# A two-layer graph network on eight cores: first norm's scale and offset folded into the q/k/v weights, four weight loads, products that begin with the high halves, and a new order of calls

## The chip, the cores and the metric

One Trainium2 chip, all 8 cores. Each core runs the same program on its own sixteen graphs of the 128 and nothing is exchanged. The time is that of the device, in microseconds (us), for the slowest core. A core has a matrix engine (TensorE, PE in the profile), a vector engine (VectorE, DVE), a scalar engine (ScalarE, ACT), GpSimd (POOL), and SyncE (SP), which here issues all transfers. Each takes its own instructions in order and waits on semaphores for the others.

## The reference

`x` is (128, 64, 256) in fp32, `adj` (128, 64, 64) in integers. First comes one attention block with a residual, a norm and an MLP:

```
nx = layernorm(x) * ln1_g + ln1_b
q, k, v = nx @ wq + bq, nx @ wk + bk, nx @ wv + bv        # 8 heads of 32
bias = where(adj > 0, 0.1 * adj * adj, -inf)
x1 = x + (softmax(q k^T / sqrt(32) + bias) v) @ wo + bo
x2 = x1 + gelu((layernorm(x1) * ln2_g + ln2_b) @ w1 + b1) @ w2 + b2    # 256 -> 1024 -> 256
```

Then two layers of a second network ("net 1"), each with one head of width 128:

```
a = softmax(mask(q k^T / sqrt(128)))
x = layernorm(x + (a x) @ Wc^T) * ln_g + ln_b
```

## The kernel before

A core's 1024 rows (sixteen graphs of 64) are cut into four **chains** of 256 rows, that is, two tiles of 128 rows, or four graphs. Every stage is a Python function of the chain `g`: `a_*` is attention, `m_*` the MLP, `l_*` net 1. Each engine's program is a list of such calls, written out by hand; that list alone sets the order on the engine, and semaphores tie the lists together. An engine can't pass a call that waits.

All large products are made in three parts for precision. Each operand is kept as a high half (rounded by ACT to a shorter format, `fp32r`) and a low half (what the rounding left, computed by DVE or POOL). `product` adds high x high, low x high and high x low in one PSUM bank: three records per block of 128 x 128 x 256. This needs, for every activation, a turn (transpose) on PE, a high half and a low half.

The start of chain `g` in attention, by engine:

- SP loads x of the chain, the column vectors (`cols`: norm scales, biases), the weights q and k in one load, v and o in one load, adj, then w1 and row vectors.
- DVE takes statistics (`a_norm`, `norm_join`; L1089, L1098). POOL takes the root of the variance (L904, L908) and centres and scales the rows into `x_hat` (L916, `a_normalise`).
- PE turns `x_hat` (L294, `a_turn`). ACT reads the bank, multiplies by `ln1_g` and adds `ln1_b`, which lie along partitions now (`a_full`, L636), and writes `x_norm`; then it makes the high half (`a_hi`, L626) and DVE the low half (`a_lo`, L1109).
- PE makes q and k (`a_qk`), v (`a_v`), then scores per tile (`a_scores`, L362). ACT and DVE spread k into blocks (`a_k`, L661 and L1125). DVE adds the edge bias, takes the maximum, subtracts it; ACT takes the exp; DVE sums and inverts; POOL scales; PE turns the probabilities (`a_turn_p`, L373), multiplies with v (`a_values`, L386) and by wo (`a_out`).
- The second norm follows, with a turn of its own (`m_turn`), then four `m_up` with gelu on ACT, then `m_down`. Net 1 has `l_turn`, `l_qk`, `l_xw`, `l_scores` (L449), `l_turn_p` (L458) and `l_mix` (L467), twice.

Every product record has line L286 in the profile, every turn of rows L294. `warm_up` (L312) multiplies the identity by itself; nothing reads the result. `fold_bv` (L319) makes bv times wo on PE, which DVE adds to `bo`. PSUM has 8 banks, two per chain, used in turn by that chain's jobs. DVE also makes edge terms from adj (`edge_terms`, L1078 to L1085).

The beginning of the lists before: PE `warm_up(14), a_turn(0), warm_up(6), fold_bv, a_turn(1), a_qk(0, 0), a_qk(0, 1), a_qk(1, 0), ...`; ACT `a_full(0), a_hi(0), split_qk, split_v, a_full(1), a_hi(1), ...`; DVE `a_norm(0), norm_join(0), a_lo(0), a_norm(1), norm_join(1), zero_k, zero_k, scale_biases, split_qk, split_v, edge_terms(0), ...`.

Of the kernel before, what the change touches and what calls it, by code (L numbers as in the profile page):

```python
# [55 lines left out]
def gnn_kernel(nc, x, adj, columns, row_vectors, wqkvo, w1, w2, w_net1, out):  # L56
    D = x.shape[1]
# [16 lines left out]
    with ExitStack() as ctx:
# [204 lines left out]
        def _(pe):  # L279
            mm = nc.tensor.matmul  # L280

            def product(dst, lhs, rhs, terms):

                parts = [(t, a, b) for t in terms for a, b in ((0, 0), (1, 0), (0, 1))]
                for n, (t, a, b) in enumerate(parts):
                    last = mm(dst, lhs(t, a), rhs(t, b), start=(n == 0), stop=(n == len(parts) - 1))  # L286
                return last
# [1169 lines left out]
```

## Time and profile before

| | us |
|---|---|
| median of 3 runs (lowest, highest) | 165.33 (165.22, 165.91) |
| the profiled execution's own time | 165.21 |
| its span, slowest core (core 6) | 163.3 |
| span of the fastest core | 162.1 |
| PE busy, share of the span | 143.7, 88% |
| ACT busy | 108.3, 66% |
| DVE busy | 101.0, 62% |
| POOL busy | 87.6, 54% |
| read from memory, written | 6.30 MB, 1.05 MB |

The span runs from the first to the last instruction of a core; the execution's own time has what lies around it as well. An engine that is busy for a small share can still be the one that all wait for during a stage. A line of the profile names the line of the kernel, the engine, the operation, what it writes and reads, and its duration; matmuls overlap, so their spacing and not their duration is the pace.

### The profile page before, as it was taken

To read this page: it belongs to the slowest core of one execution; us is meant where nothing else is said; L and a number is where in the kernel's file an instruction comes from. 1 tells how busy PE (TensorE), PEld (TensorE's weight loads), DVE (VectorE), ACT (ScalarE), POOL (GpSimd) and SP (SyncE) were. 2 spreads that over 40 slices of the span, in tenths; PEclk is the share of its full clock that TensorE was granted. 3 is DMA by queue.
4 is the path that set the end of the run, shared out by engine and by line. 5 is a ranking of instruction groups with operands and counts; after the bars stand their busy time and mean duration, and the time that the engine had idled before them with its cause. 6 is when DMAs were issued, how large, how long until landed. Compare 5 with 4: busy or idle time off the path is not lost.

```text
span 163.3 us, 3309 instructions; the slowest of 8 cores (162.1 to 163.3 us)
## 1 busy us (share of the span) xinstructions
PE 143.7 (88%) x1212; PEld 131.8 (81%) x1212; DVE 101.0 (62%) x256; ACT 108.3 (66%) x251; POOL 87.6 (54%) x124
## 2 busy tenths in 40 slices
PE   6961999999996996999999999999999999999600
PEld 6951998599774895999999999999999899988300
DVE  0249699699999973853264051123657794786694
ACT  3070769997987899976264356999582679877500
POOL 8737049085968695399959904103305320229961
PEclk9997589999999999999999999999999999999985
DMA  4989352000000016000000000000000000000113
GB/s 117 233 230 325 123 178 86 0 4 6 0 0 4 0 16 245 0 0 4 0 0 4 0 0 0 4 2 0 2 4 0 0 4 0 0 0 4 64 64 128
DMA packets 4303, 7.56 MB, mean 46 GB/s; under 512 B 1472, under 2 KB 3520, under 8 KB 3904
## 3 DMA queue, kind: packets, MB, share of 16 engines
q1 hardware_dynamic: 4288, 7.35, 14.6%
q8 instruction: 10, 0.16, 0.4%
q14 instruction: 5, 0.04, 0.1%
HBM read 6.30 MB, written 1.05 MB: 45 GB/s over the span
## 4 chain that ended last, share of the span: by engine, by line
PE 68%; DVE 15%; ACT 7%; POOL 4%; issue 3%; DVEq 0%; POOLq 0%; ACTq 0%
PE bank L286 50%; PE bank L294 4%; PE bank L467 4%; PE bank L312 4%; DVE kT L1125 2%; POOL scratch L916 2%; PE bank L362 2%; PE bank L449 2%; DVE st L1089 2%; DVE scratch L1138 2%; ACT L703 2%; DVE share L1152 2%; DVE res L1234 1%; ACT scratch L636 1%; DVE top L1142 1%
## 5 line engine op out<-in xcount | busy, mean ns | idle before, releaser
L944 POOL TENSOR_TENSOR hT_lo<-scratch,hT_hi 128x512 fp32r<-128x512 f32 x8 | 10.4, 1296 | 24.3 <-ACT hT_hi L709 24.3
L904 POOL TENSOR_SCALAR rstd<-mv 128x2 f32<-128x2 f32 x16 | 4.1, 258 | 31.4 <-DVE mv L1098 31.0
L286 PE MATMUL bank<-xT_hi,w_hi 128*128 128x256 f32 x64 | 18.7, 292 | 1.3 <-ACT scratch L703 1.3
L703 ACT ACTIVATE scratch<-bank,cols 128x256 f32<-128x256 f32 x32 | 13.4, 471 | 8.1 <-DVE hT_lo L1188 4.1
L286 PE MATMUL bank<-w_hi,hT_hi 128*128 128x256 f32 x64 | 18.6, 291 | 0.0
L286 PE MATMUL bank<-w_lo,hT_hi 128*128 128x256 f32 x64 | 18.1, 283 | 0.0
L286 PE MATMUL bank<-xT_lo,w_hi 128*128 128x256 f32 x64 | 18.1, 283 | 0.0
L286 PE MATMUL bank<-w_hi,hT_lo 128*128 128x256 f32 x64 | 18.1, 283 | 0.0
L286 PE MATMUL bank<-xT_hi,w_lo 128*128 128x256 f32 x64 | 18.1, 283 | 0.0
L1089 DVE BATCH_NORM_STATS2 st<-res 128x6 f32<-128x256 f32 x32 | 11.8, 417 | 4.4 <-DMA res<-x 4.1
L286 PEld LDWEIGHTS bank<-xT_hi,w_hi 128*128 128x128 f32 x64 | 12.2, 191 | 1.8 <-issue 1.7
L1104 DVE TENSOR_TENSOR xT_lo<-bank,xT_hi 128x512 fp32r<-128x512 f32 x12 | 8.2, 682 | 8.3 <-ACT xT_hi L716 6.3
L286 PEld LDWEIGHTS bank<-w_hi,hT_hi 128*128 128x128 f32 x64 | 12.2, 191 | 0.2
L286 PEld LDWEIGHTS bank<-w_hi,hT_lo 128*128 128x128 f32 x64 | 12.3, 192 | 0.0
L286 PEld LDWEIGHTS bank<-xT_hi,w_lo 128*128 128x128 f32 x64 | 12.3, 192 | 0.0
L286 PEld LDWEIGHTS bank<-w_lo,hT_hi 128*128 128x128 f32 x64 | 12.3, 192 | 0.0
L286 PEld LDWEIGHTS bank<-xT_lo,w_hi 128*128 128x128 f32 x64 | 12.2, 191 | 0.0
L908 POOL TENSOR_TENSOR rstd<-rstd,minus_half 128x2 f32<-128x2 f32 x16 | 11.7, 730 | 0.5
L742 ACT ACTIVATE le<-scratch,ltop 64x64 f32<-64x64 f32 x32 | 11.1, 346 | 1.2 <-DVE ltop L1209 0.9
L938 POOL TENSOR_TENSOR scratch<-scratch,share 128x512 f32<-128x512 f32 x8 | 9.1, 1140 | 5.1 <-DVE share L1156 5.1
L636 ACT ACTIVATE scratch<-bank,cols 128x256 f32<-128x256 f32 x8 | 4.1, 558 | 11.7 <-PE bank L294 11.5
L920 POOL TENSOR_TENSOR res<-res,rows 128x512 f32<-128x512 f32 x8 | 10.7, 1337 | 0.1
(117 smaller groups left out, 498.7 us busy)
## 6 DMA issues: line engine op xcount, KB each, us to landing
res<-x SPq DMA_DIRECT2D x4, 256.0 KB, 8.6
raw_a<-w_qkvo SPq DMA_DIRECT2D x2, 512.0 KB, 7.1
raw_b<-w SPq DMA_DIRECT2D x1, 1024.0 KB, 13.5
raw_a<-w SPq DMA_DIRECT2D x1, 1024.0 KB, 6.2
raw_b<-w_net SPq DMA_DIRECT2D x1, 1024.0 KB, 5.6
out<-res SPq DMA_DIRECT2D x8, 128.0 KB, 1.8
rows<-row_vectors SPq DMA_DIRECT2D x1, 768.0 KB, 12.0
scratch<-adj SPq DMA_DIRECT2D x1, 256.0 KB, 11.8
```

Of the source, the lines that this page charges most:

```text
L286: last = mm(dst, lhs(t, a), rhs(t, b), start=(n == 0), stop=(n == len(parts) - 1))
L294: last = nc.tensor.transpose(dst[:, c * ROWS + t * P:c * ROWS + (t + 1) * P], src[:, t, c * P:(c + 1) * P], ident[:])
L312: mm(bank[7][:, 0:P], ident[:], ident[:], start=True, stop=True)
L467: last = mm(dst[:, t * D:(t + 1) * D], lpT[g][:, t], lxw[g][:, t], start=True, stop=True)
L703: last = nc.scalar.activation(hf[g][:, k % 2, at], src[:, at], ACT.Gelu, bias=col["b1"][:, f:f + 1])
L742: last = nc.scalar.activation(le[at, g, t, at], ls[g][at, t], ACT.Exp, bias=ltop[at, g, t:t + 1], accum_out=lshare[at, g, t:t + 1])
L908: nc.gpsimd.tensor_tensor(rstd[:, g], rstd[:, g], minus_half[:], ALU.pow).then_inc(rstd_ready[g], 1)
L920: nc.gpsimd.tensor_tensor(res[:, g], res[:, g], row.rearrange("p (t d) -> p t d", t=1) .to_broadcast([P, TILES, D]), ALU.add).then_inc(don ...
L938: nc.gpsimd.tensor_tensor(e, e, spread(share[:, g, t]), ALU.mult).then_inc(p_ready[g], 1)
L944: nc.gpsimd.tensor_tensor(h[1], hf[g][:, k % 2], h[0].bitcast(F32), ALU.subtract)\
L1089: last = nc.vector.bn_stats(st[:, g, t], res[:, g, t])
L1104: tt(dst, src, hi.bitcast(F32), ALU.subtract).then_inc(is_drained(g, job), 1)
```

## The change

1. **Fold.** The scale `ln1_g` is multiplied into the weights q, k and v as they are split into halves, and `ln1_b` times each weight is made on PE in one-column products (`fold_b`) and added to the bias columns by DVE (`add_b`). `a_full` goes; the high and low halves of the turned rows are read straight from the PSUM bank. The centring of the first norm moves from POOL to DVE (`a_hat`), without a negated mean.
2. **Loads.** q, k, v and o are loaded separately, o behind x of chain 2. x and adj are laid out by partition ahead of the run, so that a partition's part is one piece of 2 KB in each load (before: pieces of 1 KB for x and 256 B for adj).
3. **Products** make all high x high records and those with the weights' low half first, over all terms, wait for the activation's low half only then, and add the rest. The count of records is the same.
4. **Order.** The lists of all engines are new. `warm_up` has 9 products instead of 20. Chain 3 mostly goes ahead of chain 2.

```diff
+            def load_w(n):
+                sp.dma_start(raw_a[:, n * each:(n + 1) * each], wqkvo[:, n * each:(n + 1) * each])\
+                    .then_inc(qkvo_loaded[n], 16)
             sp.dma_start(res[:, 0], x_v[0]).then_inc(x_loaded[0], 16)
             sp.dma_start(cols[:], columns).then_inc(cols_loaded, 16)
-            sp.dma_start(raw_a[:, 0:qk], wqkvo[:, 0:qk]).then_inc(qk_loaded, 16)
+            load_w(0)
+            load_w(1)
+            load_w(2)
             sp.dma_start(res[:, 1], x_v[1]).then_inc(x_loaded[1], 16)
-            sp.dma_start(raw_a[:, qk:], wqkvo[:, qk:]).then_inc(vo_loaded, 16)
-            sp.dma_start(adj_in.rearrange("p g t k -> p (g t) k"), adj_v).then_inc(adj_loaded, 16)
+            sp.dma_start(adj_in.rearrange("p g t k -> p (g t k)"), adj).then_inc(adj_loaded, 16)
             sp.dma_start(res[:, 2], x_v[2]).then_inc(x_loaded[2], 16)
+            load_w(3)
             sp.dma_start(res[:, 3], x_v[3]).then_inc(x_loaded[3], 16)
...
-            def product(dst, lhs, rhs, terms):
-                parts = [(t, a, b) for t in terms for a, b in ((0, 0), (1, 0), (0, 1))]
-                for n, (t, a, b) in enumerate(parts):
-                    last = mm(dst, lhs(t, a), rhs(t, b), start=(n == 0), stop=(n == len(parts) - 1))
+            def product(dst, lhs, rhs, terms, x_first, lo_wait=None):
+                known = ((0, 0), (0, 1)) if x_first else ((0, 0), (1, 0))
+                late = (1, 0) if x_first else (0, 1)
+                for n, t in enumerate(terms):
+                    for a, b in known:
+                        mm(dst, lhs(t, a), rhs(t, b), start=(n == 0 and b + a == 0), stop=False)
+                if lo_wait:
+                    lo_wait()
+                for n, t in enumerate(terms):
+                    last = mm(dst, lhs(t, late[0]), rhs(t, late[1]), start=False, stop=(n == len(terms) - 1))
                 return last
...
+            def fold_b(w):
+                if w == 0:
+                    pe.wait_ge(cols_loaded, 16)
+                pe.wait_ge(qkvo_loaded[w], 16)
+                for o in range(DC):
+                    for c in range(DC):
+                        last = mm(FOLD_BANKS[w][:, o:o + 1], raw_qkvo[:, w, c, o * P:(o + 1) * P],
+                                  col["ln1_b"][:, c:c + 1], start=(c == 0), stop=(c == DC - 1))
+                last.then_inc(folded, 1)
...
+            warm_up(9)
+            fold_b(0)
             a_turn(0)
+            fold_b(1)
+            a_qk(0, 0)
+            fold_b(2)
+            a_qk(0, 1)
+            a_v(0)
...
+            def split_w(w):
+                act.wait_ge(qkvo_loaded[w], 16)
+                for c in range(DC):
+                    last = nc.scalar.activation(w_qkvo[0][:, w, c], raw_qkvo[:, w, c], ACT.Identity,
+                                                scale=col["ln1_g"][:, c:c + 1])
+                last.then_inc(w_hi, 1)
...
-            a_full(0)
+            split_w(0)
             a_hi(0)
-            split_qk()
-            split_v()
-            a_full(1)
-            a_hi(1)
...
+            def a_hat(g):
+                dve.wait_ge(rstd_ready[g], 2)
+                for t in range(TILES):
+                    ts(x_hat[g][:, t], res[:, g, t], mv[:, g, t, 0:1], rstd[:, g, t:t + 1], ALU.subtract, ALU.mult)\
+                        .then_inc(hat_ready[g], 1)
```

The new lists, as far as the MLP:

- PE: `warm_up(9), fold_b(0), a_turn(0), fold_b(1), a_qk(0,0), fold_b(2), a_qk(0,1), a_v(0), fold_bv, a_turn(1), a_scores(0,0), a_scores(0,1), a_qk(1,0), a_qk(1,1), a_turn(3), a_v(1), a_turn(2), a_qk(3,0), a_qk(3,1), a_scores(1,0), a_scores(1,1), a_v(3), a_turn_p(0,0), a_turn_p(0,1), a_qk(2,0), a_values(0), a_qk(2,1), a_scores(3,0), a_out(0), a_turn_p(1,0), a_turn_p(1,1), a_v(2), a_scores(2,0), a_values(1), a_scores(2,1), m_turn(0), a_out(1), a_scores(3,1), m_up(0,0), m_up(0,1), m_up(0,2), a_turn_p(3,0), m_turn(1), m_up(0,3), a_turn_p(2,0), m_up(1,0), m_up(1,1), a_turn_p(3,1), m_up(1,2), a_values(3), m_up(1,3), a_turn_p(2,1), a_out(3), a_values(2), m_down(0,0), m_down(0,1), a_out(2), m_down(1,0), ...`
- DVE: `zero_k(0,0), zero_k(0,1), a_norm(0), norm_join(0), a_hat(0), scale_biases, split_w(0), add_b(0), a_lo(0), split_w(1), add_b(1), split_w(2), a_norm(1), add_b(2), edge_terms(0), norm_join(1), a_k(0), a_norm(2), a_hat(1), a_norm(3), edge_terms(1), split_o, edge_terms(2), norm_join(3), edge_terms(3), a_lo(1), a_add(0,0), norm_join(2), a_max(0,0), a_add(0,1), a_hat(3), a_shift(0,0), a_max(0,1), add_bv, a_hat(2), a_shift(0,1), a_lo(3), a_k(1), ...`
- ACT: `split_w(0), a_hi(0), split_w(1), split_w(2), a_q(0), a_k(0), split_o, a_v(0), a_hi(1), split_1(0), split_1(1), a_q(1), split_1(2), a_hi(3), a_k(1), a_hi(2), a_exp(0,0), ...`, and later `m_gelu(0,0), m_gelu(0,1), split_l(1), a_copy_p(3,0), a_exp(3,1), m_hi(1), a_exp(2,1), m_gelu(1,0), ...`, where the order before was `m_gelu(0,0), a_copy_p(2,1), a_copy_p(3,0), a_exp(3,1), m_gelu(0,1), a_hi_o(2), m_gelu(0,2), ...`
- POOL: `zero_v(0), zero_k(1,0), zero_k(1,1), zero_v(1), a_root(0), a_root(1), zero_le, a_root(3), split_1(0), a_root(2), a_add_bo(1), ...`

## Rows read from the trace of the kernel before

**Rows 1.** The page: busy us, share of the span, instructions of each engine.
```profile
PE 143.7 (88%) x1212; PEld 131.8 (81%) x1212; DVE 101.0 (62%) x256; ACT 108.3 (66%) x251; POOL 87.6 (54%) x124
```

**Rows 2.** The chain that ended last, first 26 us: start, us, what.
```profile
7.84 0.67 PE bank L294 x4
8.60 1.03 ACT scratch L636 x2
...
13.53 2.13 POOL scratch L916 x2
...
15.70 1.12 PE bank L294 x4
16.82 9.17 PE bank L286 x60
```

**Rows 3.** Timeline of several engines: start, us, instruction, [idle before, releaser].
```profile
5.72 0.71 POOL L908 TENSOR_TENSOR rstd<-rstd,minus_half 128x2 f32<-128x2 f32 x1
...
10.32 0.69 DVE L1109 TENSOR_TENSOR xT_lo<-scratch,xT_hi 128x512 fp32r<-128x512 f32 x1 [5.17 <-ACT xT_hi L626]
...
38.93 4.02 DVE L1125 TENSOR_SCALAR kT<-bank,cols 32x256 f32<-32x256 f32 x8
...
52.17 0.66 PE L294 MATMUL bank<-ident,scratch 128*128 128x128 f32 x4 [1.42 <-POOL scratch L916]
...
158.44 0.85 DVE L1241 SCALAR_TENSOR_TENSOR res<-res,rstd,rows 128x256 f32<-128x256 f32 x2
```

**Rows 4.** Windows: length, busy of PE, PEld, DVE, ACT, POOL, PEclk, DMA, GB/s.
```profile
12.00:16.00 4.00, 0.49 (x3) 0.30 (x3) 3.72 (x6) 0.00 (x0) 3.44 (x6) 0.80 0.96 329
16.00:20.00 4.00, 4.00 (x20) 4.00 (x19) 2.49 (x6) 2.69 (x6) 0.00 (x0) 0.50 0.46 147
```

**Rows 5.** Timeline of PE, two product records that follow one another.
```profile
17.04 0.41 PE L286 MATMUL bank<-xT_lo,w_qkvo_hi 128*128 128x256 f32 x1
17.26 0.41 PE L286 MATMUL bank<-xT_hi,w_qkvo_hi 128*128 128x256 f32 x1
```

**Rows 6.** The chain that ended last, pieces on PE behind 25 us.
```profile
25.99 1.01 PE bank L362 x8
...
68.34 1.08 PE bank L386 x32
...
79.69 0.44 PE bank L294 x4
80.13 5.75 PE bank L286 x48
...
103.02 0.38 PE bank L449 x8
...
127.47 0.87 PE bank L467 x4
...
151.27 1.11 PE bank L467 x4
```

**Rows 7.** Timeline of SP: first and sixth of the transfers it issues.
```profile
0.73 0.44 SPq L253 DMA_DIRECT2D res<-x  x1
...
3.18 0.43 SPq L258 DMA_DIRECT2D scratch<-adj  x1
```

**Rows 8.** DMA issues in windows, by issue time: KB, us to landing.
```profile
res<-x SPq DMA_DIRECT2D x1, 256.0 KB, 3.4
...
raw_a<-w_qkvo SPq DMA_DIRECT2D x1, 512.0 KB, 5.9
...
raw_a<-w_qkvo SPq DMA_DIRECT2D x1, 512.0 KB, 8.3
...
scratch<-adj SPq DMA_DIRECT2D x1, 256.0 KB, 11.8
```

**Rows 9.** Groups by line and shape: xcount, busy us, mean ns, idle before.
```profile
L703 ACT ACT_TABLE_LOAD x3 | 3.8, 1283 | 0.1
...
L1085 DVE TENSOR_SCALAR pen<-scratch 128x512 f32<-128x512 int32 x1 | 0.4, 414 | 0.0
```

More of the change, by code:

```diff
@@ L302, in rows_product @@
                 for t in tiles:
-                    last = product(dst[:, t * D:(t + 1) * D], lambda c, s: lhs(c, s, t), rhs, terms)
+                    last = product(dst[:, t * D:(t + 1) * D], lambda c, s: lhs(c, s, t), rhs, terms, True,
+                                   lo_wait if t == 0 else None)
                 if TILES - 1 in tiles:
@@ L338, in a_qk @@
                 job = ("a_q", "a_k")[w]
+                if g >= 2 and w == 0:
+                    pe.wait_ge(biases, 3 if g == 2 else 5)
+                pe.wait_ge(w_lo, w + 1)
                 if w == 0:
-                    pe.wait_ge(w_lo, 1)
-                wait_split(g, "a_xT")
+                    wait_hi(g, "a_xT")
                 dst = wait_empty(pe, g, job)
@@ L517, in _ @@
-            a_out(2)
-            a_values(3)
+            a_turn_p(2, 0)
             m_up(1, 0)
             m_up(1, 1)
+            a_turn_p(3, 1)
+            m_up(1, 2)
+            a_values(3)
+            m_up(1, 3)
+            a_turn_p(2, 1)
             a_out(3)
-            m_up(1, 2)
-            m_up(1, 3)
+            a_values(2)
             m_down(0, 0)
+            m_down(0, 1)
+            a_out(2)
+            m_down(1, 0)
+            m_turn(3)
+            l_turn(0, 0)
+            m_down(1, 1)
@@ L525, in _ @@
+            m_up(3, 0)
+            l_qk(0, 0)
             m_turn(2)
-            m_down(0, 1)
+            l_xw(0, 0)
+            l_scores(0, 0)
+            m_up(3, 1)
+            l_turn(1, 0)
             m_up(2, 0)
             m_up(2, 1)
-            l_turn(0, 0)
+            l_qk(1, 0)
+            l_turn_p(0, 0)
+            l_xw(1, 0)
             m_up(2, 2)
-            m_turn(3)
-            m_down(1, 0)
-            m_down(1, 1)
-            l_qk(0, 0)
-            l_xw(0, 0)
-            l_turn(1, 0)
@@ L621, in split_l, with turned_hi @@
                 nc.scalar.activation(quarter_l(w_l[0], k), quarter_l(raw_l, k), ACT.Identity).then_inc(w_hi, 1)
-            def norm_hi(g, job):
-                wait_drained(act, g, job)
-                nc.scalar.activation(xT[0][:, g], x_norm[g], ACT.Identity).then_inc(hi_ready[g], 1)
+            def turned_hi(g, job):
+                src = wait_filled(act, g, job)
+                nc.scalar.activation(xT[0][:, g].rearrange("p c r -> p (c r)"), src[:], ACT.Identity)\
+                    .then_inc(hi_ready[g], 1)
             def a_hi(g):
-                norm_hi(g, "a_xT")
-            def a_full(g):
-                act.wait_ge(cols_loaded, 16)
-                src = wait_filled(act, g, "a_xT")
-                for c in range(DC):
-                    last = nc.scalar.activation(x_norm[g][:, c], src[:, c * ROWS:(c + 1) * ROWS], ACT.Identity,
-                                                bias=col["ln1_b"][:, c:c + 1], scale=col["ln1_g"][:, c:c + 1])
-                last.then_inc(is_drained(g, "a_xT"), 1)
+                turned_hi(g, "a_xT")
             def a_q(g):
-                act.wait_ge(biases, 1)
+                act.wait_ge(biases, 2)
                 src = wait_filled(act, g, "a_q")
@@ L691, in m_hi @@
             def m_hi(g):
-                norm_hi(g, "m_xT")
+                wait_drained(act, g, "m_xT")
+                nc.scalar.activation(xT[0][:, g], x_norm[g], ACT.Identity).then_inc(hi_ready[g], 1)
             def m_gelu(g, k):
@@ L712, in l_hi @@
             def l_hi(g, l):
[L714 to L717 removed]
+                turned_hi(g, f"l{l}_xT")
             def l_copy_qk(g, l):
@@ L1320, in _ @@
             a_sum(3, 1)
+            m_lo(1)
+            a_max(2, 1)
+            a_share(3, 1)
+            a_shift(2, 1)
+            a_sum(2, 1)
             h_lo(0, 0)
-            a_share(3, 1)
+            a_share(2, 1)
+            a_lo_o(3)
+            h_lo(0, 2)
+            h_lo(1, 0)
             a_lo_o(2)
-            m_full(1)
-            h_lo(0, 2)
-            m_lo(1)
+            a_residual(3)
+            m_norm(3)
+            norm_join(3)
+            h_lo(1, 2)
+            y_residual(0)
```

510 lines of the change are left out of this document (252 added, 258 removed).

## The prediction

> **What bounds the kernel now.** I read the page's busy line first, then the chain that ended last, then the windows and timelines of its first 60 us. The busy line [rows 1] shows TensorE (PE) at 88% and nobody else above 66%, so the question is where PE is not doing needed work. The chain [rows 2] answers for the start. PE turns chain 0's tiles at 7.84, but its first real product starts only around 16.5: between them lie ACT's scale and offset (1.03), its high copy, DVE's low half (at 10.32, [rows 3]), then chain 1's statistics, because DVE takes them in order behind that low half, and POOL's centring of chain 1 (two instructions, 2.13). PE cannot pass any of it: `a_turn(1)` stands ahead of `a_qk(0, 0)` in its queue. So chain 0's products wait for chain 1. What PE does before 15.7 (20 warm-up products, one turn, `fold_bv`) is in no later wait's way.
>
> The idle time also costs clock. The granted clock is 0.80 of full in 12 to 16 and 0.50 (1.2 of 2.4 GHz) in 16 to 20 [rows 4], behind a stretch in which PE was busy 0.49 of 4 us. The 60 records from 16.82 take 9.17 us [rows 2]; at the full pace of 5.75/48 = 0.120 each [rows 6] they would take 7.2, so the lower level, where records start 0.21 apart [rows 5], costs 2.0, and turn 1 costs 1.12 - 0.44 = 0.7 more.
>
> From 15.7 the queue of PE is nearly the whole time. Its work at full pace, from calls in the code and the paces in [rows 6]: 768 product records at 0.1198 = 92.0; 23 turns of four transposes at 0.44 (15 of rows, 8 of probabilities) = 10.1; 8 score calls at 1.01 = 8.1; 4 value calls at 1.08 = 4.3; in net 1, 8 score calls at 0.38, 16 transposes at 0.11 (a quarter of a turn) and 8 mixes at 0.87 = 11.8. Sum 126.3. PE ends at 151.27 + 1.11 = 152.4 [rows 6]. 152.4 - 15.7 = 136.7 = 126.3 + 2.7 (clock) + 7.7 (PE waiting). Up to chain 0's second turn at 52.17 [rows 3] the work is 31.0 of it (by the same paces), so 36.5 - 31.0 - 2.7 = 2.8 of waiting lies before and 4.9 behind it. The tail behind PE's end is 163.3 - 152.4 = 10.9. The profiled execution took 1.9 more than its span, and lies 0.1 below the median of the runs (165.21 against 165.33).
>
> **The change, part by part.**
>
> *Order and product 0.* `a_turn(1)` now stands behind all of chain 0's q, k and v. What then sets the first product? x of chain 0 lands at 0.73 + 3.4 = 4.1 [rows 7, 8]. Its root on POOL ended at 6.43 [rows 3]; without the negated mean I put it at 6.2. The centring goes to DVE: two instructions of 256 columns. Their form is not in the trace. Below, half of the 0.41 of a 512-wide tensor-scalar each, 0.41 the pair [rows 9]; above, the pair of three-operand instructions that took 0.85 at 158.44 [rows 3]. I take 0.6, nearer the former, since it is the same operation on the same memory: 6.8. PE's turn takes 0.67 to 1.12 [rows 2], so 7.8 at the latest; ACT copies the high half straight out of the bank (one 512-wide instruction, about 0.6, the two 256-wide ones took 1.03): 8.5. So PE begins `a_qk(0, 0)` at 8.6, with its four high-half records, and DVE's low half (0.69) is ready at 9.2, about when they end. The old start of dense work was 15.7: **7.1 earlier**.
>
> *The loads.* They matter only if the weights come later than that. Landings go by bytes ahead of them (issues 0.49 apart, [rows 7], landings [rows 8]): 0.26 MB at 4.1, 0.79 (q and k joined) at 1.72 + 5.9 = 7.6, 1.58 (v and o) at 11.0; adj, at 1.84, at 15.0. By this line Wq (0.53 MB) lands at 5.9, Wk at 7.6, Wv at 8.3 to 9, adj (now 1.58) at 11.0, Wo (2.1) near 14. Wq's high halves are on ACT by 6.6 and its low halves on DVE by 7.9: in time.
> The Trainium skill speaks against this edit: "DMA: Bandwidth & Descriptors", Rules for kernel authors, says to coalesce small transfers and to use 1 MiB or more for the most bandwidth. In [rows 8] a 256 KB load landed in 3.4 and 512 KB in 5.9, so splitting loses no visible rate; were the rule to decide, Wq would land with the old pair at 7.6, and the sum would be 1.5 to 2 longer.
>
> *Folding.* Removed from ACT: 4 x 1.03 of `a_full`. Removed from POOL: 4 x 1.1 of centring and the small ones round it. Added to DVE: 8 centring instructions, 1.6 to 3.4 in all, I take 2.4; the weights' low halves are as wide as before. These are hidden where DVE is not the one waited for; at DVE's limit (below) they count in full. Added to PE: 12 one-column fp32 products, 24 records. No such row; below, 0.05 (a record of the 64-column products, 0.38/8), above, 0.22 (0.87/4), twice that at the lower clock. `fold_b(0)` and `fold_b(1)` lie where PE waits for the hats and high halves. `fold_b(2)` stands between products: 8 records, 0.4 to 1.8, I take 0.9. `fold_bv`, before in idle time, now stands behind `a_v(0)`: 4 records at 0.22 = 0.9. **Together 1.8 later.**
>
> *What is late next.* Chain 0's q, `fold_b(2)`, k, v keep PE until 8.6 + 3 x 12 x 0.12 + 0.9 = 13.8; DVE's low halves of Wk and Wv are made by 10.0 and 10.9, each before PE asks. Then Wo (14) and `a_turn(1)`, whose hat DVE makes only behind the edge term (adj, 11.0), `a_k(0)` (2.0, half of the 4.02 in [rows 3]) and chain 2's statistics: 15.9. PE waits 1.2 net of `fold_bv`. Behind it I went through the four queues, at 0.6 per DVE instruction of 512 columns and 2.0 per `a_k`: small waits of 1.6 until `m_turn(0)`, DVE dense throughout. With the clock cost unchanged at 2.7, `m_turn(0)` is at 8.6 + (31.0 + 1.8) + 2.8 + 2.7 = 46.9, 5.3 earlier than at 52.17.
>
> *From there on.* 95.3 of PE work either way. Before, 4.9 of waiting, much of it while ACT went from gelu to exp and back, with a table load of 1.28 each time (three of six on gelu's line, [rows 9]). By the new order there are six again, but it lets chain 1's gelus and products fill in, and high-half-first products start 0.6 before each late low half. I take 2.0 in the middle and 1.5 at the end: 3.5. The reordering of products adds or removes no record. The order of the tail is the same but for one small reciprocal: 10.9.
>
> Sum: 163.3 - 7.1 + 1.8 + (1.2 + 1.6 + 3.5 - 7.7) = 163.3 - 7.1 + 1.8 - 1.4 = 156.6 span, plus 1.9: **158.5**.
>
> On a choice above: the Trainium skill, "VectorE: DVE Perf Modes", The perf-mode tier table, gives fp32 tensor-scalar from SBUF two elements a cycle and tensor-tensor one. Here [rows 3, 9] agree (512 columns in 0.41 against 0.69 at 10.32). By it the eight centrings cost 1.7 and not 2.4, and the sum would fall by less than that, as only part lies on the path.
>
> **The rivals.**
>
> *DVE becomes the bound and keeps the attention stage's length.* For: DVE stands in the attention stage between PE's scores and every exp, two `a_k` alone 4.02 in a piece [rows 3], and it gets 2.4 to 3.4 more. Against: it sat idle 5.17 before 10.32 [rows 3] and now starts its work earlier. If `m_turn(0)` comes only at 50 to 51, the time is 161.5 to 163.5. Chance 0.12.
>
> *Transfers, not order, set the start.* Wq at 7.6, adj at 15.0 as before [rows 7, 8]: the edge term, which stands ahead of `norm_join(1)` and `a_k(0)` on DVE, holds hat 1 to 19.9, and PE idles 4 more: 162 to 163.5. Against it: less stands ahead of adj now, and its rows of 256 B become rows of 2 KB. Chance 0.11. (The rule of the Trainium skill cited above, from "DMA: Bandwidth & Descriptors", Rules for kernel authors, would end in this case.)
>
> *The change does nothing here:* the early products are given back at the first wait common to both kernels. It would need PE to wait 6.7 more before 52; [rows 3] show 1.42 ahead of `m_turn(0)`. 164.5 to 166. Chance 0.04.
>
> *Slower, by the clock.* 9 warm-up calls instead of 20, then thin folds: the clock may be at 0.50 from the first product on and stay there while PE has gaps. Price 0.21 - 0.12 = 0.09 per record [rows 5, 6]. It decides from 6.7/0.09 = 74 records on, beyond the 22 paid before (2.0/0.09), so if 0.50 lasted past about 27 us: 166 to 170. Against: of the 60 records from 16.82 all but 22 ran at the full pace, so dense products did bring the clock back. Chance 0.05.
>
> *Better: the waits vanish too.* Floor 8.6 + 126.3 + 1.8 + 10.9 + 1.9 = 149.5; with half of my waits 153 to 155. Chance 0.08.
>
> *The forecast:* 155 to 161.5, chance 0.60.
>
> **How the numbers follow.** The likeliest case gives 158.5. The forecast's 0.60, the first two rivals up to 163.5 (0.23) make 0.83 from 155 to 163.5; I lower the bottom to 154.5 for the unknown prices of hats and folds. A measurement here can tell about 0.5% (0.8 us) from no change: faster 0.60 + 0.23 + 0.08 less 0.02 = 0.89, within 0.05, slower 0.06.
>
> **What would show it.** First `a_qk` product near 8.6 and not past 10.5; hat instructions on DVE 0.2 to 0.4 each; Wq landed by 6, adj by 12; turn 1 at 16; `m_turn(0)` at 47; PE's end near 145.7; tail 10.9. Wrong would be: clock 0.50 over more than 30 records, turn 1 later than 19, or over 8 us of waiting behind 47.

## The result, and the profile after

The changed kernel takes 169.61 us (median, 168.41 to 170.62): ratio to the kernel before 1.024, interval 1.021 to 1.027. It is slower. Ratios here and below leave out the executions that lie over 1.5% above the fastest of their kernel or in which the cores of one die were slower, while medians, where they are given, are of all. Forecast were 158.5 and a range of 154.5 to 163.5. The profiled execution took 169.71, with a span of 167.8 on its slowest core, again core 6.

The busy line of the page, which answers to [rows 1]:

```profile
PE 147.7 (88%) x1214; PEld 135.7 (81%) x1214; DVE 108.5 (65%) x271; ACT 105.5 (63%) x247; POOL 81.7 (49%) x108
```

PE has the same share, of a longer span. Three marks in the timeline of PE split the difference. Core 6: `m_turn(0)` at 53.73 (before 52.17, [rows 3]), the start of the last mix at 158.82 (before 153.88), the end of the span at 167.8 (before 163.3). So 1.6 us are lost up to `m_turn(0)`, 3.4 between there and the last mix, and 0.4 comes back behind its start. (The last mix itself took 2.04 and not 1.10, with a granted clock of 0.68 in 157 to 161. PE's end so moved from 154.98 to 160.86, and what lies behind PE's end fell from 8.3 to 6.9.) The same marks, each the median over the eight cores of a kernel's profiled execution:

| | first `a_qk` product | turn 1 | `m_turn(0)` | `m_turn(0)` to PE's end |
|---|---|---|---|---|
| before | 16.2 | 15.4 | 51.5 | 102.8 |
| after | 10.1 | 20.6 | 51.8 | 106.3 |

The first product does come 6 us earlier. By turn 1 this lead is gone, although the work in between is what the forecast counted. Behind PE's end 0.6 comes back on the median core (8.4 before, 7.7 after).

**The start.** The chain that ended last, core 6 (start, us, what):

```profile
1.63 6.57 DMA raw_a<-w_qkvo
8.20 0.14 issue
8.34 1.84 PE bank L335 x8
10.18 0.96 PE bank L307 x4
11.13 1.50 PE bank L335 x8
12.63 1.06 PE bank L295 x4
...
15.40 1.50 PE bank L335 x8
```

L335 is `fold_b`, L307 the turn, L295 the high-half records (the late ones are L299). Wq lands at 8.20. `fold_b(0)` waits for it in front of `a_turn(0)`, and holds that turn up. `x_hat` had been ready since 6.84, as VectorE's (DVE's) timeline shows; its next row is the second centring, chain 1's:

```profile
6.10 0.74 DVE L1160 TENSOR_SCALAR scratch<-res,mv,rstd 128x256 f32<-128x256 f32 x2 [1.27 <-POOL rstd L940]
...
22.46 0.72 DVE L1160 TENSOR_SCALAR scratch<-res,mv,rstd 128x256 f32<-128x256 f32 x2
```

The windows of core 6 (columns as in [rows 4]; PEclk is the third number from the right):

```profile
8.00:12.00 4.00, 3.66 (x18) 3.69 (x19) 1.17 (x4) 1.74 (x4) 0.00 (x0) 0.53 1.07 415
12.00:16.00 4.00, 4.00 (x20) 4.00 (x20) 2.96 (x8) 1.86 (x6) 0.00 (x0) 0.50 1.00 316
16.00:20.00 4.00, 4.00 (x20) 4.00 (x20) 0.90 (x6) 0.58 (x2) 1.83 (x3) 0.50 0.09 23
20.00:24.00 4.00, 3.76 (x21) 3.14 (x22) 3.92 (x11) 3.83 (x10) 0.00 (x0) 0.76 0.00 0
```

The granted clock is at its lower level (1.2 GHz) until about 22, under all of chain 0's q, k and v, although PE is busy without a gap. Before, all eight cores lost a stretch of this kind from 12 to 20 (core 6 in [rows 4]; on all of them 0.55 to 0.80 in 12 to 16 and 0.50 to 0.59 in 16 to 20). Now the cores differ: in 12 to 16 cores 2, 3, 5 and 6 are at 0.50, cores 1 and 4 at 0.94 and 0.98, cores 0 and 7 at 1.00. The spacing of the records says more (see the last section): on every core some of chain 0's 36 records for q, k and v are 0.21 apart, 11 on cores 0, 1 and 4, 23 to 33 on the others. The slowest core sets the time, and core 6 is the one that lost most. Its turn 1, and core 0's:

```profile
23.24 0.66 PE L307 MATMUL bank<-ident,scratch 128*128 128x128 f32 x4 [0.24 <-DVE scratch L1160]
```

```profile
19.32 0.66 PE L307 MATMUL bank<-ident,scratch 128*128 128x128 f32 x4 [1.27 <-DVE scratch L1160]
```

Core 0 waits 1.27 there for the hats, core 6, late already, 0.24.

**Behind `m_turn(0)`.** All waits of PE over 0.22 us on core 6, after:

```profile
65.31 0.36 PE L295 MATMUL bank<-xT_hi,w_hi 128*128 128x256 f32 x1 [0.75 <-issue]
70.30 0.35 PE L295 MATMUL bank<-xT_hi,w_hi 128*128 128x256 f32 x1 [1.15 <-ACT scratch L741]
102.36 0.35 PE L295 MATMUL bank<-xT_hi,w_l_hi 128*128 128x256 f32 x1 [0.66 <-issue]
103.51 0.51 PE L299 MATMUL bank<-xT_lo,w_l_hi 128*128 128x256 f32 x2 [0.44 <-DVE xT_lo L1144]
106.61 0.36 PE L295 MATMUL bank<-xT_hi,w_hi 128*128 128x256 f32 x1 [0.24 <-ACT scratch L741]
108.72 1.10 PE L506 MATMUL bank<-scratch 128*128 128x256 f32 x4 [0.44 <-ACT scratch L784]
157.86 0.44 PE L497 MATMUL bank<-ident,le 128*128 128x128 f32 x2 [1.29 <-ACT le L777]
158.82 2.04 PE L506 MATMUL bank<-scratch 128*128 128x256 f32 x4 [0.52 <-ACT scratch L784]
```

and before:

```profile
64.78 0.36 PE L286 MATMUL bank<-xT_hi,w_hi 128*128 128x256 f32 x1 [1.32 <-ACT scratch L703]
129.00 0.36 PE L286 MATMUL bank<-xT_hi,w_l_hi 128*128 128x256 f32 x1 [0.23 <-issue]
151.27 1.10 PE L467 MATMUL bank<-scratch 128*128 128x256 f32 x4 [0.52 <-ACT scratch L749]
152.92 0.44 PE L458 MATMUL bank<-ident,le 128*128 128x128 f32 x2 [0.55 <-ACT le L742]
153.88 1.10 PE L467 MATMUL bank<-scratch 128*128 128x256 f32 x4 [0.52 <-ACT scratch L749]
```

5.5 against 3.1: the new places are one more wait near 70, four at 102 to 109, and a longer one at the last turn of probabilities (L497, before L458). What ACT does there, in its timeline:

```profile
67.37 0.63 ACT L717 ACTIVATE scratch<-scratch 128x512 f32<-128x512 f32 x1 [2.15 <-DVE scratch L1197]
68.02 1.28 ACT L741 ACT_TABLE_LOAD   x1
...
88.80 0.60 ACT L670 ACTIVATE xT_hi<-bank 128x512 fp32r<-128x512 f32 x1 [6.20 <-PE bank L307]
...
94.55 0.84 ACT L758 ACTIVATE scratch<-bank,cols 128x256 f32<-128x256 f32 x2 [4.52 <-PE bank L299]
...
98.56 1.28 ACT L777 ACT_TABLE_LOAD   x1
...
102.94 1.28 ACT L741 ACT_TABLE_LOAD   x1
```

L717 is `a_exp(2, 1)`, which waits 2.15 for DVE in front of `m_gelu(1, 0)`. L777 is `l_exps(0, 0)`, put between two gelus of chain 3: two table loads and net 1's first exps make the high halves and gelus behind them late, after a stretch in which ACT had stood 6.20 and 4.52.

### The profile page after: what moved, and what is told of

The parts are those of the page before. It is cut to its first block, busy times and chain, and to the rows that moved or that the text cites. A ratio compares the mean times of both kernels' runs of the same rounds, so it can differ in the third digit from the quotient of the medians.

```text
span 167.8 us, 3317 instructions; the slowest of 8 cores (162.7 to 167.8 us)
## 1 busy us (share of the span) xinstructions
PE 147.7 (88%) x1214; PEld 135.7 (81%) x1214; DVE 108.5 (65%) x271; ACT 105.5 (63%) x247; POOL 81.7 (49%) x108
## 4 chain that ended last, share of the span: by engine, by line
PE 58%; ACT 16%; DVE 15%; issue 5%; DMA 4%; SPq 0%; DVEq 0%
PE bank L295 27%; PE bank L299 13%; PE bank L506 4%; DMA raw_a<-w_qkvo 4%; ACT scratch L741 3%; PE bank L307 3%; PE bank L335 3%; ACT L741 2%; PE bank L418 2%; DVE res L1281 2%; DVE st L1129 2%; ACT v L711 2%; DVE scratch L1197 2%; PE bank L394 2%; DVE scratch L1160 1%
## 5 line engine op out<-in xcount | busy, mean ns | idle before, releaser
L936 POOL TENSOR_SCALAR rstd<-mv 128x2 f32<-128x2 f32 x16 | 4.7, 294 | 49.9 <-DVE mv L1138 49.4
L1144 DVE TENSOR_TENSOR xT_lo<-bank,xT_hi 128x512 fp32r<-128x512 f32 x16 | 10.9, 689 | 16.1 <-ACT xT_hi L670 10.3
L295 PE MATMUL bank<-xT_hi,w_hi 128*128 128x256 f32 x64 | 17.6, 298 | 2.1 <-ACT scratch L741 1.4
L976 POOL TENSOR_TENSOR hT_lo<-scratch,hT_hi 128x512 fp32r<-128x512 f32 x8 | 10.3, 1289 | 15.9 <-ACT hT_hi L747 15.8
L295 PE MATMUL bank<-xT_hi,w_lo 128*128 128x256 f32 x64 | 16.7, 283 | 0.0
L295 PE MATMUL bank<-w_hi,hT_hi 128*128 128x256 f32 x64 | 16.1, 290 | 0.0
L295 PE MATMUL bank<-w_lo,hT_hi 128*128 128x256 f32 x64 | 15.7, 283 | 0.0
L670 ACT ACTIVATE xT_hi<-bank 128x512 fp32r<-128x512 f32 x12 | 7.1, 600 | 12.7 <-PE bank L307 12.5
L295 PEld LDWEIGHTS bank<-xT_hi,w_hi 128*128 128x128 f32 x64 | 12.2, 190 | 3.4 <-issue 3.1
L741 ACT ACTIVATE scratch<-bank,cols 128x256 f32<-128x256 f32 x32 | 13.4, 472 | 1.9 <-POOL hT_lo L976 1.4
L299 PE MATMUL bank<-xT_lo,w_hi 128*128 128x256 f32 x64 | 13.0, 285 | 0.0
L758 ACT ACTIVATE scratch<-bank,cols 128x256 f32<-128x256 f32 x16 | 6.7, 473 | 9.9 <-PE bank L299 9.7
L1238 DVE TENSOR_TENSOR hT_lo<-scratch,hT_hi 128x512 fp32r<-128x512 f32 x8 | 7.4, 931 | 8.4 <-ACT hT_hi L747 8.4
L777 ACT ACTIVATE le<-scratch,ltop 64x64 f32<-64x64 f32 x32 | 11.1, 347 | 1.9 <-DVE ltop L1256 1.6
L295 PEld LDWEIGHTS bank<-w_hi,hT_hi 128*128 128x128 f32 x64 | 12.2, 191 | 0.1
L295 PEld LDWEIGHTS bank<-w_lo,hT_hi 128*128 128x128 f32 x64 | 12.2, 191 | 0.0
L295 PEld LDWEIGHTS bank<-xT_hi,w_lo 128*128 128x128 f32 x64 | 12.2, 191 | 0.0
L698 ACT ACTIVATE kT<-bank,cols 32x256 f32<-32x256 f32 x16 | 7.4, 465 | 5.7 <-issue 3.4
```

Source lines behind the costliest of these rows:

```text
L295: mm(dst, lhs(t, a), rhs(t, b), start=(n == 0 and b + a == 0), stop=False)
L299: last = mm(dst, lhs(t, late[0]), rhs(t, late[1]), start=False, stop=(n == len(terms) - 1))
L698: last = nc.scalar.activation(kT[at, g % 2, c, :, j, :], keys(src[at, c * ROWS:(c + 1) * ROWS]), ACT.Identity, bias=col["bk"][at, c:c + 1])
L741: last = nc.scalar.activation(hf[g][:, k % 2, at], src[:, at], ACT.Gelu, bias=col["b1"][:, f:f + 1])
L777: last = nc.scalar.activation(le[at, g, t, at], ls[g][at, t], ACT.Exp, bias=ltop[at, g, t:t + 1], accum_out=lshare[at, g, t:t + 1])
L976: nc.gpsimd.tensor_tensor(h[1], hf[g][:, k % 2], h[0].bitcast(F32), ALU.subtract)\
```

## The experiments

Eighteen kernels. Ratios are to the kernel before on the same chip, with 95% intervals; (first, turn 1, `m_turn(0)`, behind) are the four marks of the table above. "Behind" is `m_turn(0)` to PE's end.

### 1. The lists, the warm-ups, the folds, the products: each undone alone

```diff
-            [the four new lists]
+            [the four lists of before; fold_b(0), fold_b(1), fold_b(2) ahead of fold_bv, add_b behind split_v]
```

> The changed kernel with its fold, its four loads and its high-half-first products, but the lists of calls of the kernel before on all engines (the folds in front of fold_bv, each hat behind its statistics). If the new lists cause the loss (their waits behind the second turn of chain 0: 9.2 us of PE waiting against 4.9), this is no slower than before: 162 to 165.5 us. If the fold or the loads cause it (18 us of early products at half clock, late weights, eight more DVE instructions), it stays at 168 or above.

1.0398 (1.0382 to 1.0414), marks 20.7, 20.0, 57.8, 102.6. Slower still, but by another wait of its own, on PE, core 2:

```profile
19.07 2.07 PE L344 MATMUL bank<-raw_a,cols 128*128 128x256 f32 x4 [6.81 <-DVE cols L1093]
```

`fold_bv` waits for DVE's last `add_b`, in a list not made for it. So this run says nothing on the start, but it says that behind `m_turn(0)` the old lists take 102.6, as in the kernel before (102.8), with folds, loads and products new.

```diff
-            warm_up(9)
+            warm_up(16)
```

> The changed kernel with 16 warm-up products instead of 9, so that PE is busy until the weights land. If the granted clock of the first 44 product records (0.50) is what cost the early start, 2.5 to 3.5 us come back: 166 to 167 us. If what PE gains at the start is lost in later waits anyway, or the new lists decide, it stays within 1 us of 169.6.

1.0066 (1.003 to 1.0102), from five of ten executions, marks 10.1, 17.9, 49.3, 106.2. By this ratio seven small products that nothing reads take 2.9 us off the time; by the medians of all executions (169.61, 167.59) it is 2.0. Turn 1 is 2.7 earlier, and the first product comes no later. In the profiled execution (168.97) seven cores run all of chain 0's products at the full pace. Core 2 has 33 records 0.21 apart, with a granted clock of 0.50 in 12 to 20, turn 1 at 22.55 and the longest span, 167.1. So 16 warm-ups make the lower clock at the start rarer and do not rule it out.

```diff
-            fold_b(0)
...
-            fold_b(1)
...
-            fold_b(2)
```

> The changed kernel without its 24 one-column fold records; the term of the norm's offset in q, k and v is left out, all else stays. They took 4.8 us of PE on the slowest core. If the start decides the end, the time falls by 3 to 5 us, to 165 to 166.5. If later waits absorb it, by under 1.5 us, to 168 or above.

1.0018 (0.9992 to 1.0044), marks 8.6, 17.4, 48.0, 106.9. (`ln1_b`'s part is left out of q, k and v.) Without the twelve small products turn 1 is 3.2 earlier and the time 3.7 less. Part of that may be the clock and not their length: records 0.21 apart end at 15.3 at the latest here, and at 21.6 in the changed kernel. Both this and the last edit repair the same stretch, so their gains do not add.

```diff
-                for n, t in enumerate(terms):
-                    for a, b in known: ...
+                parts = [(t, a, b) for t in terms for a, b in ((0, 0), (1, 0), (0, 1))]
```

> The changed kernel with each product's three parts interleaved as before and the wait for the low half in front of all of them. If beginning with the high halves helps as meant, this is 0.5 to 2 us slower than 169.6. If it does nothing (the low halves are ready when PE asks) it is the same within 0.5 us; if it hurts, it is faster.

1.0509 (1.0478 to 1.054), marks 10.0, 20.5, 52.3, 109.1: with the old order of records and the wait in front, the new lists lose another 2.8 behind `m_turn(0)` and 4.4 in the time, by the ratios. The new products help; they are no part of the loss.

### 2. One part alone on the kernel before

```diff
+            [loads and layout of the change, nothing else]
```

> The kernel before with nothing but the changed loads: x and adj in pieces of 2 KB, q, k, v and o loaded one by one, o behind x of chain 2. If late weights came from the splitting, q and k are both there later than 7.6 us, and the time rises by 0.5 to 2 us. If the loads are off the path (turn 1 sets the start), it stays within 0.5 us of before.

1.0003 (0.9989 to 1.0018). Neither gain nor loss. (This is the rule on coalescing of the Trainium skill that the prediction weighed, "DMA: Bandwidth & Descriptors", Rules for kernel authors: the run has the splitting and the longer rows together, and the two show no cost at these sizes.)

```diff
+            [product as in the change, nothing else]
```

> The kernel before with only the new order inside a product and its late wait for the low half. Interleaving as before cost the changed kernel 3.9 us. If the gain belongs to the product's order itself, before gets 1 to 4 us faster: 161.5 to 164. If it belongs to the new lists alone (they call products sooner than the low halves are made), before stays within 0.5 us.

0.9978 (0.9961 to 0.9994): 0.4 us, in lists where little waits for a low half.

```diff
             warm_up(6)
+            a_qk(0, 0)
+            a_qk(0, 1)
             fold_bv()
             a_turn(1)
-            a_qk(0, 0)
-            a_qk(0, 1)
...
 VectorE
-            a_norm(1), norm_join(1), ..., split_qk()
+            split_qk(), a_norm(1), norm_join(1)
```

> The kernel before, unfolded, with chain 0's q and k ahead of turn 1 on PE and their low halves ahead of chain 1's statistics on DVE. By the prediction's reading the products of chain 0 waited for chain 1 for nothing: the first product moves from 16.5 to about 12.5 and the time falls by 1 to 3 us. If DVE in the attention stage takes it back, or the clock falls instead, it stays within 0.8 us.

1.0093 (1.0071 to 1.0115), marks 12.3, 17.2, 52.4, 102.8. Without the fold, moving chain 0's products forward gains nothing: the first product waits for ACT's scaled copy (1.03), its high copy of both weights (1.04 in one piece) and DVE's low half of both (1.23), and then, on six cores, runs in a window with a clock of 0.57 to 0.63; turn 1 is 1.8 later than before.

### 3. The new start in front of the old lists

```diff
-            warm_up(9)
+            warm_up(16)
             [fold_b, a_turn(0), chain 0's q and k as in the change]
-            a_v(0), fold_bv(), a_turn(1), [new lists]
+            a_turn(1), [lists of before from here on, fold_bv() behind a_v(0)]
```

> The changed kernel's fold, loads and products; the lists of the kernel before from the scores on, and a start in which chain 0's q and k stand ahead of turn 1, with 16 warm-up products and fold_bv behind a_v(0) (in the first run with the old lists, turn 1 had to wait for it until 19 to 20 us). The lists of before took 102.6 us from the second turn of chain 0 to the last PE record in that run, the new ones 106 to 109. If the new lists behind that turn are the cause of the loss, this is faster than before: turn at 48 to 50, time 160 to 163.5 us. If the fold or the DVE work it adds is, it is no faster than before: 165 or more.

**0.9909 (0.9893 to 0.9925), 163.72 us, faster than both kernels.** Marks 9.8, 15.1, 49.9, 102.6. This is fold, loads, products and early start, with 16 warm-ups and `a_v(0)` behind turn 1, without the new lists. The windows of its core 6:

```profile
8.00:12.00 4.00, 4.00 (x36) 3.76 (x34) 1.97 (x6) 2.19 (x5) 0.00 (x0) 1.00 0.97 198
12.00:16.00 4.00, 2.90 (x25) 2.65 (x24) 3.35 (x12) 0.84 (x2) 2.06 (x3) 1.00 1.00 310
16.00:20.00 4.00, 3.22 (x17) 2.86 (x16) 3.55 (x8) 3.01 (x7) 0.00 (x0) 0.70 0.63 211
```

and its folds in the chain:

```profile
8.14 0.79 PE bank L335 x8
```

0.79, against 1.84 and 1.50 in the changed kernel.

```diff
-            warm_up(16)
+            warm_up(9)
```

> The faster variant (old lists, early start) with 9 warm-up products instead of 16. In the changed kernel 16 in place of 9 were worth 3 us. If the clock of the first products decides, this is 1.5 to 3 us slower than 163.7; if the old lists hide it behind DVE's work, within 0.5 us.

1.0092 (1.0056 to 1.0128), marks 10.1, 16.8, 51.8, 102.6: 1.8% slower by seven warm-ups alone, as in the new lists. Its windows, core 0:

```profile
8.00:12.00 4.00, 4.00 (x23) 4.00 (x24) 2.72 (x8) 2.63 (x7) 0.00 (x0) 0.59 1.08 409
12.00:16.00 4.00, 4.00 (x21) 4.00 (x20) 3.35 (x12) 0.84 (x2) 2.06 (x3) 0.50 0.98 308
```

Five of its eight cores are at 0.50 in 12 to 16, none of the other kernel's. By the spacing of records all eight have 11 to 22 of the 24 records of chain 0's q and k 0.21 apart, and with 16 warm-ups none has. More is not better, though:

```diff
-            warm_up(16)
+            warm_up(22)
```

> The faster kernel (old lists, early start, 16 warm-ups) with 22 warm-ups. 9 instead of 16 cost 3 us. Theory (more TensorE work ahead of the first product keeps the granted clock up until Wq has landed): another 0.5 to 1.0 us off, ratio 0.986. Rival (16 already end after the columns and Wq land, so six more only delay the folds): same or up to 0.5 us slower, ratio 0.991 to 0.994.

0.9987 (0.9973 to 1.0002), marks 10.8, 16.3, 51.05, 102.6. The theory fell. The warm-ups end 1.8 later, past the time at which the hats and Wq are there, and the first product and turn 1 come 1.0 to 1.2 later. 16 is the best of the three numbers tried. PE's timeline on core 0, with 16 and with 22:

```profile
1.55 5.39 PE L326 MATMUL bank<-ident 128*128 128x128 f32 x32 [1.55 <-POOL ident L906]
```

```profile
1.56 7.15 PE L326 MATMUL bank<-ident 128*128 128x128 f32 x44 [1.56 <-POOL ident L906]
```

```diff
-            fold_b(0), fold_b(1), fold_b(2)
```

> The kernel with the old lists from the scores on, the early start and 16 warm-ups, without the 12 small products of fold_b: ln1_b's part is left out of q, k and v. In the faster kernel these took 0.95 for every eight records at full clock, 1.4 in all. Theory (with the clock full they cost their own length, hardly more): ratio 0.982 against 0.991. Rival (the start waits for Wq and for the hats there, the folds fill waiting time): within 0.2% of 0.991.

0.9921 (0.9899 to 0.9943), marks 9.1, 14.75, 49.5, 102.6. My theory fell, the rival held: in this start the folds cost nothing that this can measure. Turn 1 waits here for chain 1's hats, so the folds fill a wait, and they find the clock up. The run does not separate the two; in the changed kernel they lengthened the path and found the lower clock.

```diff
             a_qk(0, 1)
+            a_v(0)
             a_turn(1)
             a_qk(1, 0)
             a_qk(1, 1)
-            a_v(0)
             fold_bv()
...
             [on ScalarE a_k(0) ahead of chain 1's high copy]
```

> The faster variant (old lists, early start) with chain 0's v ahead of turn 1 and ACT's k of chain 0 ahead of chain 1's high copy. PE idled there from 14.3 to 17 us but for one turn, and the clock fell to 0.50 behind it. If filling that hole pays, 1 to 2 us: 162 us. If DVE sets the attention stage, within 0.5 us of 163.7.

0.9926 (0.9888 to 0.9964), which looks like no difference from 0.9909, but comes from three of eleven executions. Seven others took 166.6 to 168.4 and one 176.6; the median of all is 166.83, 1.0% above the kernel before. In the profiled one (167.06; marks 10.8, 18.7, 53.45, 102.6) five cores have a granted clock of 0.50 to 0.63 in 12 to 16. So this run does not show that v ahead of turn 1 is harmless. The four kernels that have it together with 16 warm-ups (this one, the first with 16 warm-ups, and the last two of the next part) have executions 4 to 5 us apart (one at 176.6 aside). The three with 16 or 22 warm-ups and v behind turn 1 stay within 1.3 us in all their 22 executions. Why was not tested.

### 4. The waiting behind `m_turn(0)`

```diff
 ScalarE
-            l_exps(0, 0)    (between m_gelu(3, 0) and m_gelu(3, 1))
...
+            l_exps(0, 0)    (behind all gelus, ahead of l_exps(1, 0); l_copy_p(0, 0) and, on PE and DVE,
+                             l_turn_p(0, 0), l_mix(0, 0) and l_total(0, 0) later with it)
```

> The changed kernel with chain 0's first exps of net 1 moved behind all gelus on ACT (and what follows them on PE and DVE), so that two of six table loads go. They stand in the stretch (98 to 109 us) in which PE waits for gelus. If the table loads there are the cause of the new lists' extra 3.4 to 4.3 us of waiting behind chain 0's second turn, 2 to 3 us come back: 167 us. If the gelus are late for another reason, under 1 us: 169 or above.

1.0165 (1.0133 to 1.0198), behind 104.9 and not 106.3: the move is worth 1.4, most of the 1.78 that PE waited at 102 to 109.

```diff
-            [chain 2's calls] [chain 3's calls]
+            [chain 3's calls] [chain 2's calls], and x of 3 stored ahead of x of 2
```

> The changed kernel with the names of chains 2 and 3 exchanged in all new lists, so that chain 2 goes first. The buffers of the gelus' results have two slots, chosen by chain modulo 2: chain 3's first high copy waits for both m_down calls of chain 1, chain 2's only for those of chain 0. ACT sat idle from 82.6 to 94.5 us but for two copies. If this sharing is the cause, 2 to 3.5 us come back: 166 to 167.5 us. If the late second norms of these chains are, it stays within 1 us of 169.6.

1.0395 (1.0316 to 1.0473), behind 106.1. My theory, that chains 1 and 3 block each other over the shared `hT`, fell: what was to come back did not. What this kernel loses lies ahead, with `m_turn(0)` at 53.6.

```diff
 TensorE
-            l_turn_p(2, 1), l_scores(3, 1), l_mix(2, 1)
+            l_scores(3, 1), l_turn_p(2, 1), l_mix(2, 1)
 ScalarE
-            l_copy_p(2, 1), l_copy_xw(3, 1)
+            l_copy_xw(3, 1), l_copy_p(2, 1)
```

> The changed kernel with one exchange at its end: TensorE's l_scores(3, 1) ahead of l_turn_p(2, 1), and ScalarE's l_copy_xw(3, 1) ahead of l_copy_p(2, 1), as the kernel before has them. Theory (this exchange is part of the waiting added behind m_turn(0)): the last wait at l_mix(2, 1), 1.29 in the changed kernel and 0.55 in the kernel before, falls back to about 0.55, m_turn(0) to TensorE's last record takes 105.5 (106.2 now), ratio 1.020. Rival (the exponentials that the last two turns wait for are not ready sooner, ScalarE sets them): 106.2 and 1.024, no difference.

1.0285 (1.0244 to 1.0326): the time shows nothing, since its slowest core (7) had turn 1 only at 22.9. Behind is 105.9, 0.4 less, and PE's last wait of that kind is what it was before:

```profile
158.63 0.44 PE L497 MATMUL bank<-ident,le 128*128 128x128 f32 x2 [0.55 <-ACT le L777]
```

```diff
 ScalarE
-            a_exp(2, 1), m_gelu(1, 0), a_copy_p(3, 1), m_gelu(1, 1)
+            m_gelu(1, 0), a_copy_p(3, 1), a_exp(2, 1), m_gelu(1, 1)
```

> The changed kernel with ScalarE's a_exp(2, 1) moved from ahead of m_gelu(1, 0) to behind it, at the price of one more pair of table loads. In the changed kernel ScalarE stood 2.15 for VectorE's a_shift(2, 1) there, loaded the table, and TensorE waited 0.75 at 65.3 and 1.15 at 70.3 for the gelu behind it. Theory (this is the part of the waiting that the other two moves leave open): both TensorE waits go, m_turn(0) to the end falls by 1.0 to 1.9 to about 104.7, ratio 1.015. Rival (ScalarE is as late after the two added loads of 1.28 each): the waits only move, 106.2, ratio 1.024.

1.0384 (1.0333 to 1.0436), behind 108.7: 2.4 worse, beyond both theories. ACT is what PE waits for in this stretch, and the two more loads (2.57) count nearly in full:

```profile
67.66 1.28 ACT L717 ACT_TABLE_LOAD   x1
...
69.60 1.28 ACT L741 ACT_TABLE_LOAD   x1
```

```profile
71.88 0.45 PE L295 MATMUL bank<-xT_hi,w_hi 128*128 128x256 f32 x1 [2.36 <-ACT scratch L741]
```

> The changed kernel with all four together: 16 warm-ups, l_exps(0, 0) behind the gelus, a_exp(2, 1) behind m_gelu(1, 0), l_scores(3, 1) ahead of l_turn_p(2, 1). Theory (the loss is these places and nothing else of the new lists): 3.0 of the start and 1.45 + 0.7 + 1.3 behind m_turn(0), so m_turn(0) to the end about 102.8 and 163.2 us, ratio 0.987, within 0.5 us of the kernel with the old lists and the early start (0.991). Rival (the new lists lose elsewhere too, waits move on as one is taken away): m_turn(0) to the end stays over 104, ratio 0.995 or more.

(Its diff is those of this part, but the swap, and `warm_up(16)`.) 1.0113 (1.0065 to 1.016), from four of six executions, behind 107.2: the loss of the last edit eats the gains of the others. Without it:

```diff
+            [warm_up(16), l_exps(0, 0) later, l_scores(3, 1) ahead of l_turn_p(2, 1)]
```

> The kernel with all four moves without the one that made it slower (a_exp(2, 1) stays ahead of m_gelu(1, 0)): 16 warm-ups, l_exps(0, 0) behind the gelus, l_scores(3, 1) ahead of l_turn_p(2, 1). If the places add up: m_turn(0) to TensorE's end 106.25 - 1.45 - 0.35 = 104.45, ratio 0.997. Rival (waits move on): above 105.5, ratio 1.005.

0.9972 (0.9955 to 0.9989), from nine of twelve executions (the other three took 167.7 to 168.4), marks 9.6, 17.5, 48.5, 104.7. The three places add up nearly as computed. The changed kernel becomes 0.3% faster than the one before by seven more warm-ups and a few moved calls.

## Why the prediction was wrong, step by step

| step | forecast | core 6 | median of cores |
|---|---|---|---|
| Wq lands (start of ACT's first L644) | 5.9 | 8.2 | 5.9 (5.0 to 8.2) |
| hats of a chain | 0.6 | 0.74 | |
| first product | 8.6 | 12.49 | 10.1 |
| turn 1 | 15.9 | 23.24 | 20.6 |
| turn 1 to `m_turn(0)` | 31.0 | 30.5 | 30.5 |
| `m_turn(0)` | 46.9 | 53.7 | 51.8 |
| `m_turn(0)` to PE's end, against before | -1.4 | +4.3 (0.9 of it in the last mix) | +3.5 |

**What held.** That chain 0's products can start earlier (6.1 on the median core, 4.0 on core 6); Wq's landing in the middle of the cores; the first hats (chain 2's, beside POOL, took 1.69, so that all four pairs made 3.9 and not 2.4); the length of the stretch from turn 1 to `m_turn(0)` (30.5 where 31.0 was forecast, and 35.9 before, with chain 0's products still in it), although DVE is busy 3.83 to 4.00 of every 4 us from 24 to 52; that loads and layout together are harmless.

**"`fold_b(0)` and `fold_b(1)` lie where PE waits" failed.** `fold_b(0)` waits for a transfer ahead of `a_turn(0)`, on the slowest core 1.4 us beyond the hats, then both take 1.84 and 1.50 and not 0.4 to 1.8 hidden. Of core 6's 3.9 at the first product, 1.5 is that `fold_b(0)` starts at 8.34 where the turn was forecast for 6.8, 1.7 its length ahead of the turn, and the rest `fold_b(1)` behind it. Even core 0, whose Wq came at 5.0, had its first product at 10.33, since `fold_b(1)` stood behind Wk and took 1.7. I had one landing time for all cores, where the time goes by the slowest.

**"Clock cost unchanged" failed.** From the first product to turn 1 the forecast had 7.3; core 6 took 10.75. Chain 0's q took 2.71 and not 1.44, k and v 5.2 and not 2.9, `fold_b(2)` 1.56 and not 0.9, `fold_bv` 0.1 more, less 1.0 of waiting that was covered by them: 1.3 + 2.3 + 0.7 + 0.1 - 1.0 = 3.4 more, with not one record added. The rival "slower, by the clock" had this mechanism, and was given 0.05. That its time (166 to 170) was met is luck: its sum wanted 0.50 past 27 us, and 0.50 ended near 22. The rest came from the folds and from behind `m_turn(0)`. My reason against it was that before the dense products had brought the clock back after 22 records. Here, on core 6, it stayed down over nearly all 36 of chain 0's. The warm-ups, which I had called out of any later wait's way, count: 9 instead of 16 cost 3.0 us in the old lists and 2.9 (2.0 by medians of all) in the new ones.

**"Waiting behind falls from 4.9 to 3.5" failed.** The 4.9 was itself misread: 152.4, which the forecast took for PE's end, is the end of the last mix but one [rows 6], and the last ended at 154.98. So before, 102.8 us for 95.3 of work held 7.5 of waiting and small gaps, and the tail was 8.3 and not 10.9. The stretch grew on every core (106.1 to 107.1 behind, before 102.8 to 103.6), whatever the start did: core 4 reached `m_turn(0)` at 48.6, where the earliest core before had 50.9, and its span was 162.7, where the shortest before was 162.1. All kernels with the old lists show 102.5 to 102.8. I had counted the table loads, six in both, and not what stands behind each on ACT. Shown: 1.4 for `l_exps(0, 0)` between gelus and 0.4 for the last scores. With both moved, 104.7 remains, 2.1 over the 102.6 of the old lists: that stays open. PE's rows at 65 and 70 hold 1.90 of waiting where before had 1.32; the one edit tried there was worse. The rest I cannot place.

**Where the forecast gain is.** It existed: 0.9909 with the old lists and 16 warm-ups. It is less than forecast (158.5 would be 0.959). Of the 5.3 forecast up to `m_turn(0)` 1.6 is there. In the chain of that kernel turn 1 waits for chain 1's hats, whose statistics DVE begins only behind the last low halves of the weights:

```profile
10.88 0.88 DVE w_qkvo_lo L1106 x2
...
11.84 0.66 DVE st L1129 x2
...
14.15 1.34 DVE scratch L1160 x2
...
15.54 0.67 PE bank L307 x4
```

So turn 1 came at 15.1 (median), 0.3 earlier than before. The other 1.3 fits chain 0's q and k being done by then, but these are 2.9 of work at full pace. DVE is busy 3.88 to 4.00 of every 4 us from 20 to 52 on that kernel's core 6, so the rival "DVE becomes the bound" may hold the rest there. No run tests it.

## What to carry to other kernels

Products that nothing reads, at the head of a program, can be work that counts: before cutting them, look at the granted clock and at the spacing of records in the first dense stretch, on every core and not on one. Six more than the best number tried cost 1.3 us. Thin products ahead of the first real one cost their price at the clock they find, and a wait for a transfer among them must be priced by the latest core. On an engine that changes function tables, count what is queued behind each load and who waits for it, not how many loads there are.

## What the hardware showed unexpectedly

The granted clock does not tell the whole pace at the start. Core 0 of the changed kernel has this window and these records:

```profile
8.00:12.00 4.00, 3.62 (x17) 3.40 (x17) 3.02 (x8) 2.19 (x5) 0.00 (x0) 1.00 0.97 230
```

```profile
10.90 0.41 PE L295 MATMUL bank<-xT_hi,w_qkvo_hi 128*128 128x256 f32 x1
11.11 0.41 PE L295 MATMUL bank<-xT_hi,w_qkvo_lo 128*128 128x256 f32 x1
```

1.00 by the window, and yet 0.21 apart, the pace of the lower level [rows 5]. Core 7 reads 1.00 as well and has records 0.21 apart until 17.7. A full clock row at the start is no proof; the spacing of records is.

A fold of eight one-column records took 0.79 to 1.84, so 0.10 to 0.23 each: hardly less than a record of 256 columns at the same clock (0.12 and 0.21). So columns were hardly the price.

DVE's centring and subtraction, 0.72 and 0.69 elsewhere, took more than twice that beside 512-wide instructions of POOL (core 6 of the changed kernel):

```profile
30.86 1.69 DVE L1160 TENSOR_SCALAR scratch<-res,mv,rstd 128x256 f32<-128x256 f32 x2
32.47 1.76 DVE L1197 TENSOR_TENSOR scratch<-scratch,top 128x512 f32<-128x512 f32 x1
```

```profile
31.03 1.38 POOL L952 TENSOR_TENSOR res<-res,rows 128x512 f32<-128x512 f32 x1 [1.80 <-DVE rows L1097]
32.36 3.01 POOL L921 TENSOR_TENSOR w_lo<-raw_b,w_hi 128x512 fp32r<-128x512 f32 x2
```

The Trainium skill, "SBUF — State Buffer", Who interferes with whom, has the two engines' shared port pair as an exclusive lock that one holds for a whole instruction. The rows agree: DVE's extra 0.97 and 1.07 are each shorter than the POOL instruction beside them, 1.38 and about 1.5.
